# A graph network on one core: three neighbour-mean layers gather node rows instead of weighted rows

**Profile.** How to read it: one execution, slowest core, us unless ns; L and a number is a source line. 1 busy time by engine, 2 the same in 40 slices (tenths; PEclk the granted TensorE clock), 3 DMA queues, 4 the chain that set the end, 5 groups by cost and what they waited for, 6 DMA issues and landing times. The chain is left out here.

```text
span 8926.0 us, 120434 instructions
## 1 busy us (share of the span) xinstructions
PE 5682.3 (64%) x21363; PEld 4171.1 (47%) x21388; DVE 4558.4 (51%) x9105; ACT 2185.1 (24%) x5933; POOL 5354.5 (60%) x5953
## 2 busy tenths in 40 slices
PE   6665657856666555565555655552655599976565
PEld 4444436644554444454444544442444444444444
DVE  7656555666666445544455455445333333334444
ACT  2555544433334000020000200001000044433332
POOL 0577760057775677757777577774777600047776
PEclk9988889978888888888888888886777799987777
DMA  2222237643333333333333333333333333433333
GB/s 60 90 106 105 106 129 236 212 151 105 105 105 107 109 105 105 105 99 105 105 105 105 99 105 105 105 105 111 105 105 105 112 134 134 136 118 105 105 105 116
DMA packets 569594, 1019.45 MB, mean 114 GB/s; under 512 B 106357, under 2 KB 393772, under 8 KB 569508
## 3 DMA queue, kind: packets, MB, share of 16 engines
q0 software_dynamic: 263648, 723.34, 26.8%
q1 hardware_dynamic: 294676, 288.31, 9.9%
q10 hardware_dynamic: 11184, 6.83, 0.3%
HBM read 757.50 MB, written 260.58 MB: 114 GB/s over the span
## 5 line engine op out<-in xcount | busy, mean ns | idle before, releaser
L1517 PE MATMUL ps_sum<-ring,onehot 128*128 x11936 | 3749.2, 483 | 2699.5 <-SPq L437 1489.5
L1517 PEld LDWEIGHTS ps_sum<-ring,onehot 128*128 128x128 f32 x11936 | 2891.9, 249 | 3526.0 <-issue 2975.7
L869 POOL DMA_INDIRECT ring<-table,stage x3920 | 3707.0, 946 | 1261.8 <-issue 1151.3
L1213 DVE TENSOR_TENSOR acc<-acc,ps_sum 128x256 f32 x4208 | 1767.1, 420 | 2721.6 <-PE ps_sum L1517 2236.7
L841 POOL DMA_INDIRECT by_src<-ring,stage x784 | 760.8, 970 | 350.8 <-issue 237.8
L869 POOL DMA_INDIRECT ring<-rel_table,stage x784 | 740.8, 945 | 279.3 <-issue 231.7
L652 ACT COPY stage<-D_idx 128x8 int32 (+1 forms) x294 | 57.2, 197 | 2827.2 <-PE ps_sum L1517 2825.6
L1417 PE MATMUL ps_sum<-ring,nhT 128*128 128x512 f32 x1568 | 711.2, 597 | 0.6
L884 POOL COPY acc<-zeros 128x256 f32 (+1 forms) x245 | 103.3, 423 | 996.4 <-ACT nodes L763 706.6
L1464 PE MATMUL ps_sum<-acc,keep 128*128 x1664 | 498.9, 453 | 269.3 <-DVE keep L1126 268.5
L1116 DVE TENSOR_TENSOR onehot<-ps_M,D_key 128x1024 f32<-128x1024 f32 x520 | 631.5, 1215 | 7.3 <-issue 6.7
(11 more groups left out here) (186 smaller groups left out, 3550.1 us busy)
## 6 DMA issues: line engine op xcount, KB each, us to landing
ring<-by_src SPq DMA_DIRECT2D x98, 1056.0 KB, 5.2
rel_table<-onehot SPq DMA_DIRECT2D x392, 256.0 KB, 2.1
ring<-table,stage POOLq DMA_INDIRECT x3920
table<-nt SPq DMA_DIRECT2D x196, 128.0 KB, 1.7
by_src<-ring,stage POOLq DMA_INDIRECT x784, 2.4
ring<-rel_table,stage POOLq DMA_INDIRECT x784
acc<-in_x_dram SPq DMA_DIRECT2D x12, 896.0 KB
hD<-nodes SPq DMA_DIRECT2D x49, 128.0 KB, 1.7
```

The costliest lines, as they stand in the source:

```text
L869: nc.gpsimd.indirect_dma_start(out=ring[:, slot, 0:D], out_offset=None, in_=table, in_offset=bass.IndirectOffsetOnAxis(ap=stage[:, slot:sl ...
L1213: nc.vector.tensor_tensor(a, a, ps_sum[:, of:of + 1, :], ALU.add).then_inc(added, 1)
L1517: ins = nc.tensor.matmul(ps_sum[:, of:of + 1, :], onehot[:, GROUP * (k % 2) + j, :], ring[:, ds(slot, 1), 0:D], start=not (pairs and j % 2 ...
```

**Timings so far.**

| | us |
|---|---|
| median of three runs | 8934.04 |
| the profiled execution | 8927.79 |
| its span in the trace | 8926.0 |
| TensorE busy in the span | 5682.3 |
| VectorE | 4558.4 |
| ScalarE | 2185.1 |
| GpSimd | 5354.5 |

**Task.**

```
x = x + L0(relu(layernorm(x)), ...)            # x1 from here on
h = relu(layernorm(x))
for l in range(3):
    agg = segment_sum(h[src], dst) * inv_deg
    h = h @ W_self[l] + agg @ W_neigh[l] + bias[l]
    if l < 2: h = relu(h)
x = x + h
h = relu(layernorm(x)); deg = segment_sum(1, src)
# third layer: weights dinv[row]*dinv[col], dinv = deg**-0.5, so its table holds h * dinv
```

**Change tried.** Rows are gathered, sums are multiplied.

Before, HOP, SAGE1 and SAGE2 each turned the tile h, multiplied it by W_neigh and stored the product as table; they also kept h turned in `keep` for the own product. Now each stores h itself (`put_kept`), and SAGE1, SAGE2 and SAGE3 turn the gathered sums, multiply them by W_neigh, and add inv_deg times that to the own product. The own product in passes 2 to 4 turns its tile there (copy, turn, fetch, product). Normalisation in HOP and SAGE3 becomes two tiny VectorE operations on 128x1 (`shift`, and in SAGE3 `weigh`), and the ReLU of ScalarE takes them as scale and bias. x1 is added to the own product in pass 4 (`mix`), loaded through four buffers by the SyncE queue between its relays. The square root of the degrees is taken after pass 2's staging.

```diff
+def walk_unrolled(eng, steps, do):
+
+    for it in range(-LEAD, TILES + 2):
+        steps.iteration(eng, do, it, it // 2, it % 2)
...
+        x1_bufs = [nodes[:, b:b + 7:6, :] for b in range(2)]
...
         HOP = NodeStage("hop",
-                      [("rstd", 1), ("stats", 2), ("norm", 1), ("moments", 2), ("resid", 3)],
-                      [("hT", 0), ("keep", 0), ("table", -2), ("relu", 1), ("std", 2)],
-                      [("prod", -1), ("hT", 1)], [("clear", 3)])
-
-        SAGE_V = [("sum", 3)]
-        SAGE_S = [("hT", 0), ("keep", 0), ("table", -2), ("relu", 2)]
-        SAGE1 = NodeStage("sage1", SAGE_V, SAGE_S, [("prod", -1), ("hT", 1)], [("clear", 3)])
-        SAGE2 = NodeStage("sage2", SAGE_V, SAGE_S, [("prod", -1), ("hT", 1)], [("clear", 3)])
+                      [("rstd", 1), ("stats", 2), ("shift", 1), ("moments", 2), ("resid", 3)],
+                      [("std", 2), ("relu", 1)], None, [("clear", 3)])
+
+        SAGE_V = [("sum", 1)]
+        SAGE_S = [("aT", 2), ("relu", 0)]
+        SAGE_T = [("turn", 2), ("prod", 1)]
+        SAGE1 = NodeStage("sage1", SAGE_V, SAGE_S, SAGE_T, [("clear", 2)])
+        SAGE2 = NodeStage("sage2", SAGE_V, SAGE_S, SAGE_T, [("clear", 2)])
 
         SAGE3 = NodeStage("sage3",
-                       [("rstd", 1), ("stats", 2), ("sum", 3), ("moments", 2), ("norm", 1), ("resid", 3)],
-                       [("std", 2), ("scaled", 1)], None, [("clear", 3)])
+                       [("rstd", -1), ("stats", 0), ("weigh", -1), ("moments", 0), ("shift", -1), ("sum", 1)],
+                       [("std", 0), ("aT", 3), ("scaled", -1)], [("turn", 3), ("prod", 2)], [("clear", 3)])
...
-            def __init__(self, name):
-                self.v = Steps(sem(name + "_vector"), [("fetch", 0), ("self", -1)], 0)
-                self.t = Steps(sem(name + "_tensor"), [("prod", 0)], 0)
-        own_products = {l: OwnProducts(f"own{l}") for l in (2, 3, 4)}
+            def __init__(self, name, l):
+                self.last = "mix" if l == 4 else "self"
+                self.v = Steps(sem(name + "_vector"), [("copy", 1), ("fetch", 0), ("self", -1)] + (
+                    [("mix", -1)] if l == 4 else []), 1)
+                self.t = Steps(sem(name + "_tensor"), [("prod", 0), ("turn", 1)], 1)
+        own_products = {l: OwnProducts(f"own{l}", l) for l in (2, 3, 4)}
...
-            def relay(l):
+            def relay(l, load=None):
 
                 def groups(i, ks):
                     for k in ks:
+                        if load and k % 2 == 0 and not (isinstance(i, int) and 2 * i + 3 + k // 2 >= TILES):
+                            load(2 * i + 3 + k // 2, i + (3 + k // 2) // 2, (3 + k // 2) % 2)
                         sp.wait_ge(gathered[k], 16 * GROUP * ((l - 1) * groups_of[k] + i + 1))
                         sp.sem_inc(arrived, 1)
...
+                if load:
+                    for t in range(3):
...
+                        load(t, t // 2, t % 2)
+                groups(0, range(LAP))
+                with sp.Fori(1, whole - 1) as i:
                     groups(i, range(LAP))
+                groups(whole - 1, range(LAP))
                 groups(whole, range(CHUNK_GROUPS % LAP))
...
                 sp.wait_ge(HOP.v.sem, HOP.v.at("resid", t))
-                sp.dma_start(node_rows(x1D, t), ny[b][:, :]).then_inc(x1_out[b], 16)
-
...
-            walk_sp([("x", 2), ("store", -2)], dict(x=put_x, store=put_table))
+                if not first(t):
+                    sp.wait_ge(x1_out[b], 16 * i)
+                sp.dma_start(node_rows(x1D, t), acc[:, ds(t, 1), :].rearrange("p o d -> p (o d)")).then_inc(x1_out[b], 16)
+
+            def put_kept(S, tab):
+                def do(t, i, b):
+                    sp.wait_ge(S.s.sem, S.s.at("relu", t))
+                    sp.dma_start(node_rows(tab, t), keep[:, ds(t, 1), :].rearrange("p o d -> p (o d)")
+                                 ).then_inc(S.store[b], 16)
+                return do
+            walk_sp([("x", 2), ("store", 0)], dict(x=put_x, store=put_kept(HOP, tables[2])))
...
             def load_x(t, i, b):
                 if not first(t):
-                    sp.wait_ge(SAGE3.v.sem, SAGE3.v.at("resid", t - 2))
-                sp.dma_start(nx[b][:, :], node_rows(x1D, t)).then_inc(SAGE3.load[b], 16)
+                    sp.wait_ge(SAGE3.load[b], 16 * i)
+                if not (isinstance(t, int) and t < 4):
+                    sp.wait_ge(own_products[4].v.sem, own_products[4].v.at("mix", t - 4))
+                sp.dma_start(x1_rows(i, b), node_rows(x1D, t)).then_inc(SAGE3.load[b], 16)
+            relay(4, load_x)
...
-            walk_sp([("load", 3), ("store", 0)], dict(load=load_x, store=put_table))
...
+            def relu_shifted(S, source, to, done=None):
+                def do(t, i, b):
+                    act.wait_ge(S.v.sem, S.v.at("shift", t))
+                    if done and not first(t):
+                        act.wait_ge(done[b], 16 * i)
+                    nc.scalar.activation(to(t, b), source[:, ds(t, 1), :], ACT.Relu, bias=mv[:, b, 4:5],
+                                         scale=mv[:, b, 3:4]).then_inc(S.s.sem, 1)
+                return do
+
+            def turned_sums(S):
+                def do(t, i, b):
+                    act.wait_ge(S.t.sem, S.t.at("turn", t))
+                    if not first(t):
+                        act.wait_ge(S.t.sem, S.t.at("prod", t - 2))
+                    nc.scalar.copy(nhT[b][:, :, :], TT[b]).then_inc(S.s.sem, 1)
+                return do
+
+            def relu_kept(S):
+                def do(t, i, b):
+                    act.wait_ge(S.v.sem, S.v.at("sum", t))
+                    nc.scalar.activation(keep[:, ds(t, 1), :], wide(ny[b]), ACT.Relu).then_inc(S.s.sem, 1)
                 return do
 
...
+                act.wait_ge(S.t.sem, S.t.at("prod", TILES - 1))
...
-                walk(act, S.s, dict(hT=high(S), relu=relu(S, "sum", ny), keep=keep_turned(S), table=table(S)))
-                act.wait_ge(S.s.sem, S.s.at("keep", TILES - 1))
                 stage_indices(D_idx, l)
...
-                    act.wait_ge(SAGE3.store[b], 16 * i)
-                nc.scalar.activation(nt[b][:, :], nh[b][:, :], ACT.Relu, scale=dinv[:, ds(t, 1)]).then_inc(SAGE3.s.sem, 1)
...
             stage_indices(S_idx, 5)
...
                 return [(S.store[b], 16 * n * TABLE_TILES[b]) for b in range(2)]
 
-            def clear(S, by, step):
+            def clear(S, by, step, read=None):
...
                     nc.gpsimd.tensor_copy(acc[:, ds(t, 1), :], wide(zeros)).then_inc(S.p.sem, 1)
                 walk(pool, S.p, dict(clear=do))
 
             gathers(tables[1], 1, [(hop_table_out, 16)])
-            clear(HOP, HOP.v, "resid")
+            clear(HOP, HOP.s, "relu", x1_out)
             gathers(tables[2], 2, stored(HOP))
-            clear(SAGE1, SAGE1.v, "sum")
+            clear(SAGE1, SAGE1.t, "turn")
             gathers(tables[3], 3, stored(SAGE1))
-            clear(SAGE2, SAGE2.v, "sum")
+            clear(SAGE2, SAGE2.t, "turn")
             gathers(tables[4], 4, stored(SAGE2))
-            clear(SAGE3, SAGE3.v, "sum")
+            clear(SAGE3, SAGE3.t, "turn")
             gathers(tables[5], 5, stored(SAGE3))
...
+                return do
+
+            def weigh(t, i, b):
+                dve.wait_ge(SAGE3.v.sem, SAGE3.v.at("rstd", t))
+                dve.sem_inc(passed, 1)
+                nc.vector.tensor_tensor(mv[:, b, 3:4], mv[:, b, 3:4], dinv[:, ds(t, 1)], ALU.mult).then_inc(SAGE3.v.sem, 1)
+
+            def shift(S):
+                def do(t, i, b):
+                    dve.wait_ge(S.v.sem, S.v.at("weigh" if S is SAGE3 else "rstd", t))
+                    dve.sem_inc(passed, 1)
+                    nc.vector.scalar_tensor_tensor(mv[:, b, 4:5], mv[:, b, 0:1], -1.0, mv[:, b, 3:4], ALU.mult, ALU.mult
+                                                   ).then_inc(S.v.sem, 1)
                 return do
 
...
 
+            def copy_kept(Q):
+                def do(t, i, b):
+                    if not first(t):
+                        dve.wait_ge(Q.t.sem, Q.t.at("turn", t - 2))
+                    nc.vector.tensor_copy(wide(nh[b]), tile(keep, t)).then_inc(Q.v.sem, 1)
+                return do
+
             def fetch(Q):
                 def do(t, i, b):
+                    dve.wait_ge(Q.t.sem, Q.t.at("turn", t))
                     if not first(t):
                         dve.wait_ge(Q.t.sem, Q.t.at("prod", t - 2))
-                    nc.vector.tensor_copy(nhT[b][:, :, :].rearrange("p k e -> p (k e)"),
-                                          keep[:, ds(t, 1), :].rearrange("p o e -> p (o e)")).then_inc(Q.v.sem, 1)
-                return do
+                    nc.vector.tensor_copy(nhT[b][:, :, :], TT[0]).then_inc(Q.v.sem, 1)
+                return do
+
+            def mix(t, i, b):
+                dve.wait_ge(own_products[4].v.sem, own_products[4].v.at("self", t))
```

(191 more changed lines are left out.)

2 lines of the change are left out of this document (added).

**Predicted.** The prediction took GpSimd to bound the passes, so only the four gaps between them, 383 us together, count: 25 + 22 + 6 = 53 us less, 8934 to 8881 us, with 8855 to 8908 in 8 cases of 10.

**After the run.** New time over old: 0.996, so close to no change.

The kernel after takes 8898.02 us (median of six runs, 8892.67 to 8902.31), the kernel before 8932.85 us in the same comparison: a ratio of 0.996, with a 95% interval of 0.995 to 0.997. The forecast was 8881 us. The profiled execution of the kernel after took 8899.81 us, its span is 8898.1 us.

The account below looks back on a forecast made before the run.

Parts of the forecast that it names:

- GpSimd's gathers bound the passes, and the added work falls into slack: Passes, chiefly pass 4: gathers fill nearly all 980 us, so about 50 us of added VectorE work leaves each pass's length unchanged.
- HOP loses 25 us: HOP's 115.5 us gap, bound by ScalarE: turn, two copies and product leave, about 1.85 us per tile becomes 1.4, 25 us less.
- SAGE3, in front of pass 5, loses 22 us: SAGE3's 111.5 us gap, VectorE busy for 99: residual add and normalisation leave, two tiny operations come, 22 us less.
- x1 leaves SAGE3: SAGE3's gap: the residual add, 24.5 us of VectorE time, leaves the stage, as part of the 22 us less there.
- SAGE1 and SAGE2 lose 3 us each, as TensorE keeps its work: Gaps of 79 and 77 us: TensorE's two turns and product stay, ScalarE loses half its work, about 3 us less each.
- The way to a slower kernel: Pass 4: SyncE's x1 loads between relays hold arrivals back, 5 us on each of 25 laps, about 9006 us; slower 0.03.

**Why the prediction was right on the whole and wrong on one stage.**

The main cause of the measured gain is HOP, the stage in front of pass 2. Its tiles no longer go to TensorE and back, and ScalarE does two operations per tile instead of five: the gap between the gathers there fell from 115.5 to 95.05 us. These 20.4 us are the largest part of the 34.8 us between the medians 8932.85 and 8898.02 us. With only one of the five operations, the copy of the turned tile into `keep`, taken from the kernel before, the gap fell to 106.1 us; the other operations and the way through TensorE were not taken out one by one. The range around the forecast of 8881 us, 8855 to 8908, held the time, but two thirds of the forecast gain came, and the miss in one stage was softened by 5 us more than forecast from two others.

- *GpSimd's gathers bound the passes, and the added work falls into slack.* Passes 2 and 3 changed by +0.6 and -0.1 us, but pass 4, which now also loads and adds x1, grew from 979.7 to 982.8 us. With x1 kept out of it, it took 980.3 us in two different kernels, so x1 costs about 2.5 us there. The mean of its 784 gathers was 949 ns with x1, 946 ns in the two kernels without it, and 945 before. Which of the load and the addition does it was not separated.
- *HOP loses 25 us.* The mechanism was right: from ReLU to ReLU a tile took 1.84 us before and 1.37 us after, where 1.85 and 1.4 had been forecast. These two paces make 49 x 0.45 = 22 us; nothing stood behind the other 3 us. The step that was missed is the end, from the last ReLU to the next gather: 7.4 us before and 10.3 us after. SyncE, in whose queue every store of x1 waits for the one two tiles earlier, has the table's last stores behind them, and the gather starts 2.4 us after the last of these is issued. With x1 left out (not stored, not loaded, not added) the pace stayed at 1.37 us, the end fell to 3.3 us and the gap to 88.2 us. Whether the wait or the transfers themselves hold the queue up was not separated. The Trainium skill's page "DMA: Bandwidth & Descriptors" (section "Anatomy of one DMA", on DMAs that GpSimd issues) puts most of a fixed time of about 2 us per DMA into waiting for the write's receipt. No run here separates the receipt; x1's stores of 128 KB, which SyncE issues, took a median of 1.7 us from issue to landing.
- *SAGE3, in front of pass 5, loses 22 us.* This step failed: it lost 3.8 us. The 22 us are 0.45 us for each of 49 tiles, from 1.96 to about 1.5 us, and came from the durations of the operations that go and come. From one tile's statistics to the next's it took 1.96 us before and 1.82 us after; the start of the stage, where turn, copy and product now stand ahead of the first sum, grew by 1.8 us, and the end by 1.2 us. VectorE's six operations, three of them of about 0.16 us on 128x1, last 1.56 us in sum, but they run in a loop whose register and branch instructions the profile doesn't count as busy: there a tile takes 1.87 us, and 1.42 us where the last tiles are written out. Before, six operations with durations of 2.21 us in sum overlapped and took 2.00 us in the loop and 1.68 us written out; the two that went, of 499 and 485 ns, were long, the two that came are short. With all of VectorE's tiles written out with constant addresses, and the same operations, the pace was (6080.78 - 6009.71) / 48 = 1.48 us, the gap 92.25 us and the kernel 8877.89 us: within 3 us of the gap of 89.5 us that had been forecast. So the size of the term hung on the loop; which part of it, branches or register addresses, was not separated. The Trainium skill's page "Perfetto Trace Analysis" (section "Per-instruction lifecycle") says that the recorded window of a VectorE instruction begins when it executes, and that decoding and queueing lie outside of it. The trace agrees: in 70 us of the loop VectorE was busy for 53.4 us, and of the 16.6 us between, the waits that it names add up to only 6.0 us (3.0, 2.6 and 0.4).
- *x1 leaves SAGE3.* It was worth what its duration said (24.5 us of busy time): with the addition and its loads put back there the gap was 131.8 us, 24.1 us longer, and the kernel took 8914.18 us, 16 us more than after (19.5 us more, if each is set against the kernel before of its own comparison, 8929.51 and 8932.85 us).
- *SAGE1 and SAGE2 lose 3 us each, as TensorE keeps its work.* The term was too small: they lost 5.7 and 5.6 us. A TensorE that counts as busy all the time was not at its limit: the kernel after did 223 and 224 matmuls in 40 us where the kernel before had done 193 and 199. With ScalarE's copy of the turned tile left out of the kernel before it was 206 and 208, and the gaps fell by 5.1 us in SAGE1 and 0.2 us in SAGE2; but SAGE1's gap differed by 1.9 us between two executions in which that stage was the same. So the copy explains a part in SAGE1 and hardly any of SAGE2's gain, whose cause stays open. Writing out TensorE's loop in the kernel before gained nothing.
- *The way to a slower kernel*, arrivals held back by x1's loads in pass 4, at 5 us per lap, didn't come: the pass grew by 3.1 us in all.

**What to carry to other kernels.**

Read the time per tile from the starts of the same operation on successive tiles, in the loop and in the written-out part, and not from a sum of durations: when long operations are replaced by short ones, the loop's own cost comes to the surface. An engine that leaves the path hands the end to whatever queue stands behind it, so look at when the last store is issued and not only at when the last operation ends.

**What I had not expected of the hardware.**

The same six VectorE operations took 1.87 us per tile in a loop with register addresses and 1.42 us written out with constants. The loop takes two tiles per turn, and they were not alike: 2.04 and 1.70 us. In a kernel without x1, whose loop in SAGE3 holds the same operations, they took 1.82 and 1.70 us and the gap was 102.2 us, 5.5 us shorter; what moved the one step and not the other stays open.
